# Second attention: where the probabilities are normalised, and how wide the value products are

**Trace summary.** How to read it: one execution, slowest core, us unless ns; L and a number is a source line. 1 busy time by engine, 2 the same in 40 slices (tenths; PEclk the granted TensorE clock), 3 DMA queues, 4 the chain that set the end, 5 groups by cost and what they waited for, 6 DMA issues and landing times.

```text
span 655.1 us, 9529 instructions; the slowest of 8 cores (645.8 to 655.1 us)
## 1 busy us (share of the span) xinstructions
PE 593.3 (91%) x3453; PEld 484.1 (74%) x3453; DVE 396.7 (61%) x914; ACT 281.9 (43%) x601; POOL 337.8 (52%) x256
## 2 busy tenths in 40 slices
PE   6699999889997996899999789799998998999986
PEld 6588887867765664788887668689887877889765
DVE  4145103566674805433332777989897989898854
ACT  4433334224463661533332335546443554455440
POOL 3399654110133251397663643767675758575411
PEclk9999999877897998999999989899998999999999
DMA  8532300085362223622200541222332332322000
GB/s 257 156 97 96 98 0 2 22 132 112 57 101 56 58 41 75 225 97 97 80 17 1 197 142 48 81 83 65 97 88 86 85 98 80 97 83 65 0 1 33
DMA packets 29870, 54.12 MB, mean 83 GB/s; under 512 B 9408, under 2 KB 10432, under 8 KB 29696
## 3 DMA queue, kind: packets, MB, share of 16 engines
q1 hardware_dynamic: 29824, 53.51, 30.1%
HBM read 44.65 MB, written 0.52 MB: 69 GB/s over the span
## 4 chain that ended last, share of the span: by engine, by line
PE 60%; DVE 19%; DMA 6%; ACT 6%; issue 5%; SPq 3%; POOL 0%; DVEq 0%; ACTq 0%; POOLq 0%
PE ps L586 17%; PE ps L601 10%; PE ps L1767 5%; PE ps L1685 3%; DVE r_p L1842 3%; ACT r_p L1937 3%; PE ps L1102 3%; DMA hb<-in_deq_b 3%; PE ps L1698 3%; PE ps L1792 3%; PE ps L1729 2%; PE ps L1121 2%; PE ps L1076 2%; PE ps L883 2%; DVE ps L1186 2%
## 5 line engine op out<-in xcount | busy, mean ns | idle before, releaser
L711 DVE SCALAR_TENSOR_TENSOR f_h<-ps,f_bias,f_silu 128x512 f32<-128x512 f32 (+1 forms) x24 | 16.8, 705 | 123.4 <-ACT f_silu L686 123.4
L586 PE MATMUL ps<-xh,f_hi 128*128 128x512 f32 (+1 forms) x192 | 72.5, 377 | 4.6 <-DVE xl L402 4.6
L586 PE MATMUL ps<-xh,f_lo 128*128 128x512 f32 (+1 forms) x192 | 72.3, 377 | 0.0
L586 PE MATMUL ps<-xl,f_hi 128*128 128x512 f32 (+1 forms) x192 | 72.2, 376 | 0.0
L1186 DVE CUSTOM_DVE_ANT_0 ps<-ps,a_causal 128x512 f32<-128x512 f32 (+3 forms) x128 | 58.8, 522 | 21.5 <-PE ps L1076 21.4
L735 POOL TENSOR_TENSOR f_lo<-f_raw,f_hi 128x1024 fp32r<-128x1024 f32 x22 | 53.7, 2439 | 28.9 <-ACT f_hi L650 28.3
L1664 POOL TENSOR_TENSOR r_al<-r_raw,r_ah 128x512 fp32r<-128x512 f32 x40 | 53.6, 1358 | 15.2 <-ACT r_ah L1655 11.8
L2027 POOL TENSOR_TENSOR r_t<-r_t,r_sw 128x512 f32<-128x512 f32 x22 | 28.5, 1298 | 62.2 <-DVE r_sw L1877 62.2
L1280 ACT ACTIVATE a_p<-ps 128x512 f32<-128x512 f32 (+1 forms) x96 | 44.2, 527 | 32.0 <-PE ps L1104 31.7
L1842 DVE TENSOR_SCALAR r_p<-r_p,r_inv 128x512 f32<-128x512 f32 x64 | 56.0, 916 | 1.1
L762 POOL TENSOR_TENSOR f_hl<-f_h,f_hh 128x512 fp32r<-128x512 f32 (+1 forms) x24 | 30.1, 1258 | 50.4 <-ACT f_hh L691 50.2
(11 more groups left out here) (188 smaller groups left out, 1761.2 us busy)
## 6 DMA issues: line engine op xcount, KB each, us to landing
r_raw<-in_at_w SPq DMA_DIRECT2D x80, 256.0 KB, 2.8
f_raw<-in_ffn_w SPq DMA_DIRECT2D x18, 769.0 KB, 4.6
a_raw<-in_at_w SPq DMA_DIRECT2D x10, 256.0 KB, 5.7
a_q<-a_qh SPq DMA_DIRECT2D x16, 128.0 KB, 4.3
x<-in_x SPq DMA_DIRECT2D x4, 256.0 KB, 5.2
a_k<-a_kh SPq DMA_DIRECT2D x16, 64.0 KB, 2.6
a_q<-a_ql SPq DMA_DIRECT2D x8, 128.0 KB, 5.1
a_oc<-a_o SPq DMA_DIRECT2D x8, 128.0 KB, 2.6
```

The source lines that it names most:

```text
L586: last = self.nc.tensor.matmul(pr.ps[:, bank, tok], w[buf][:, cols], x[:, c, tok], start=(c == 0 and a == 0), stop=(c == C - 1 and a == 2))
```

**Starting point.**

| | before |
|---|---|
| time, median of 3 runs | 655.46 us (654.59 to 657.42) |
| profiled execution, span of its slowest core | 655.1 us |
| spans of its 8 cores | 645.8 to 655.1 us |
| mean granted TensorE clock of the cores | 0.961 to 0.974 |
| TensorE busy | 593.3 us (91%) |
| VectorE busy | 396.7 us (61%) |
| ScalarE busy | 281.9 us (43%) |
| GpSimd busy | 337.8 us (52%) |
| VectorE's multiplications by the inverse sums | 56.0 us, 64 instructions |

**Computes.**

```python
def _L1_attn_ref(x, wq, wk, wv, wo):        # H, KV, HD, HID = 32, 8, 128, 512
    q = (x @ wq).reshape(B, T, H, HD).transpose(0, 2, 1, 3)
    k = (x @ wk).reshape(B, T, KV, HD).transpose(0, 2, 1, 3)
    v = (x @ wv).reshape(B, T, KV, HD).transpose(0, 2, 1, 3)
    q = q * cos + _rotate_half(q) * sin
    k = k * cos + _rotate_half(k) * sin
    k, v = jnp.repeat(k, 4, axis=1), jnp.repeat(v, 4, axis=1)
    scores = jnp.einsum('bhtd,bhsd->bhts', q, k) * (1.0 / np.sqrt(HD))
    scores = jnp.where(jnp.tril(jnp.ones((T, T), dtype=bool)), scores, -jnp.inf)
    att = jax.nn.softmax(scores, axis=-1)
    out = jnp.einsum('bhts,bhsd->bhtd', att, v)
    return out.transpose(0, 2, 1, 3).reshape(B, T, H * HD) @ wo
```

**Patch.** The multiplication of the exponentials by their inverse sums goes from VectorE (a tensor_scalar) to ScalarE (an activation with Copy and a scale per partition). VectorE keeps the inversion. In ScalarE's order it stands after the cast of the last rotated fill and ahead of the fetch of the new one. The value products of key tile k = 0 to 3 were 512, 512, 256 and 256 columns wide (both heads of the pair); they become 512, 384, 256 and 128, the columns of queries that can see that key tile.

```diff
--- before.py
+++ after.py
@@ -1759,10 +1759,9 @@
         both = pr.ps[:, self.O, :].rearrange("p (h n) -> p h n", h=2)
         for k in range(TB):
             d = slice(HD1 * (g % 2), HD1 * (g % 2) + HD1)
-            if k < 2:
-                ph, pl, out = pr.r_pah[:, k, :, :], pr.r_pal[:, k, :, :], both
-            else:
-                ph, pl, out = pr.r_pbh[:, k - 2, :, :], pr.r_pbl[:, k - 2, :, :], both[:, :, P:2 * P]
+            ph, pl = (pr.r_pah, pr.r_pal) if k < 2 else (pr.r_pbh, pr.r_pbl)
+            reached = slice(OWN * (k % 2), OWNQ if k < 2 else P)
+            ph, pl, out = ph[:, k % 2, :, reached], pl[:, k % 2, :, reached], both[:, :, OWN * k:OWNQ]
             for a, v, p in ((0, pr.r_vh, ph), (1, pr.r_vl, ph), (2, pr.r_vh, pl)):
                 last = nc.tensor.matmul(out, v[:, g // 2 % 2, k, d], p, start=(k == 0 and a == 0),
                                         stop=(k == TB - 1 and a == 2))
@@ -1832,14 +1831,10 @@
             self.nc.vector.tensor_tensor_reduce(scored, scored, pr.r_causal[:, SEQ - wide:], -1.0, 3e38, ALU.add,
                                                 ALU.min, pr.r_nmax[:, par, t:t + 1]).then_inc(self.max, 1)
 
-    def normalise(self, dve, h):
-        pr, nc, par = self.pr, self.nc, h % 2
+    def invert(self, dve, h):
+        pr, par = self.pr, h % 2
         dve.wait_ge(self.exp, 2 * h + 2)
-        nc.vector.reciprocal(pr.r_inv[:, par, :], pr.r_sum[:, par, :]).then_inc(self.inv, 1)
-        dve.wait_ge(self.inv, h + 1)
-        for t, at, wide in ((1, 2 * P, SEQ), (0, 0, 2 * P)):
-            p = pr.r_p[:, par, at:at + wide]
-            nc.vector.tensor_scalar(p, p, pr.r_inv[:, par, t:t + 1], None, ALU.mult).then_inc(self.prob, 1)
+        self.nc.vector.reciprocal(pr.r_inv[:, par, :], pr.r_sum[:, par, :]).then_inc(self.inv, 1)
 
     def turned_views(self, h):
 
@@ -1900,7 +1895,7 @@
         self.take(dve, ("v", 0, 1))
         self.maxima(dve, 0)
         self.take(dve, ("q", 1))
-        self.normalise(dve, 0)
+        self.invert(dve, 0)
         for h in range(H1):
             if h % 2 == 0 and h:
                 self.out_lo(dve, h // 2 - 1)
@@ -1908,7 +1903,7 @@
                 self.maxima(dve, h + 1)
             self.probs_lo(dve, h)
             if h + 1 < H1:
-                self.normalise(dve, h + 1)
+                self.invert(dve, h + 1)
             if h == 0:
 
                 self.take(dve, ("k", 1))
@@ -1937,6 +1932,14 @@
             self.nc.scalar.activation(pr.r_p[:, par, at:at + wide], pr.ps[:, bank, 0:wide], ACT.Exp,
                                       bias=pr.r_nmax[:, par, t:t + 1], scale=-1.0,
                                       accum_out=pr.r_sum[:, par, t:t + 1]).then_inc(self.exp, 1)
+
+    def normalise(self, act, h):
+
+        pr, par = self.pr, h % 2
+        act.wait_ge(self.inv, h + 1)
+        for t, at, wide in ((1, 2 * P, SEQ), (0, 0, 2 * P)):
+            p = pr.r_p[:, par, at:at + wide]
+            self.nc.scalar.activation(p, p, ACT.Copy, scale=pr.r_inv[:, par, t:t + 1]).then_inc(self.prob, 1)
 
     def probs_hi(self, act, h):
         for n, (src, hi, _) in enumerate(self.turned_views(h)):
@@ -2001,6 +2004,7 @@
         for piece in PIECES_AHEAD[PIECES_FREE + 2:]:
             self.split_hi(act, piece, nc.scalar.copy, self.w_hi_act)
         self.rotated_hi(act, ("q", 1))
+        self.normalise(act, 0)
         for h in range(H1):
             if h % 2 == 0 and h:
                 self.out_hi(act, h // 2 - 1)
@@ -2013,6 +2017,8 @@
                 self.fetch(act, ("k", 1))
             if h - 1 in self.fill_of_step:
                 self.rotated_hi(act, self.fill_of_step[h - 1])
+            if h + 1 < H1:
+                self.normalise(act, h + 1)
             if h in self.fill_of_step:
                 self.fetch(act, self.fill_of_step[h])
         self.out_hi(act, H1 // 2 - 1)
```

**Estimate beforehand.** TensorE was taken to set the pace in the second attention, with VectorE close behind. The terms -7 - 2.5 - 2.6 + 1.5 = -10.6 us, rounded to -9.5, gave 646 us, range 638 to 653.5.

**Outcome.** New time over old: 0.987, so faster.

| | before | after |
|---|---|---|
| time, median of 4 runs each | 655.03 us (653.79 to 657.42) | 646.54 us (645.08 to 648.83) |
| profiled execution, span of its slowest core | 655.1 us | 643.3 us |
| VectorE busy | 396.7 us | 355.9 us |
| ScalarE busy | 281.9 us | 314.7 us |
| TensorE busy | 593.3 us | 585.4 us |

The ratio is 0.987, 95% interval 0.9837 to 0.9904: 8.5 us or 1.3% faster, a small gain but clear of the noise. Some executions of every kernel here are some per cent longer because a group of cores ran at a lower clock, and the ratios leave them out; those of the experiments are to the kernel before in the same session, whose other 16 runs have a median of 656.39 us.

What follows compares the result with a forecast made beforehand.

Steps and rivals of the forecast that it cites:

- TensorE paces the stage, VectorE is close behind: Second attention, 440 to 600 us: TensorE busy 151.35 and VectorE 141.65 of 160 us, ScalarE only 79.12.
- 59 us and a quarter: Second attention: two multiplications per head, 1.83 us, leave VectorE; 59 us in all 32 heads, about a quarter of its load.
- 7 us of TensorE's idle time and 2 to 3 us of its clock come back, 9.5 in all: Second attention: 7 us of TensorE's waiting for VectorE's queue returns, plus 2 to 3 us from a clock falling less often.
- The drop that the prediction started from: Second attention's first 40 us: TensorE loses 6.0 us there, where the granted clock is 0.91.
- ScalarE has room for 1.0 us more per head: Second attention: ScalarE's two added passes take an estimated 1.0 us per head, 32 us, which it has room for.
- The feared outcome: ScalarE's order: waiting multiplications delay fetches and casts, half a microsecond in 20 heads, 10 us, about 663 us; slower 0.06.
- In the last heads the chain gets 1.5 us longer: Last heads: the multiplication lies on the chain; VectorE's 0.76 us becomes 1.0 us and a handover, some 1.5 us in all.
- The narrower products give 2.6 us, all on the bottleneck: TensorE's value products: 384 columns instead of 512 save 0.16 us per pair, x 16 = 2.6 us; 128 columns save nothing.
- VectorE's other operations stretch in the multiplications' place, worth 1.1 us: VectorE, second attention: other operations may stretch instead, so the sum of -10.6 us was rounded to -9.5.

**Why the prediction was right, and where a term was off.**

**Main cause.** The kernel got 8.5 us faster (655.03 to 646.54) because VectorE lost 56.0 us of multiplications, and TensorE had been waiting for VectorE's queue in the second attention. Below, the stage is that attention, from its first score product to its last output product; the loop is its middle, where later heads are still projected, and the tail its last heads. With the multiplication alone moved to ScalarE and the value products as wide as before, the stage went from 236.9 to 228.4 us; the whole change brings it to 227.5. When about as much unneeded work was put back on VectorE, with everything else as in the new kernel, the time was 656.51 us, a ratio of 1.0007 (0.9974 to 1.004) to the old one. It is the load taken off one engine, not the place the work went to.

TensorE's waits in the loop of the old kernel (total us, times, longest) are all for VectorE, 9.2 of the 9.3 us in which it is shown idle, and most are those of the key projection for a value tile that VectorE has not yet taken out of the PSUM bank they share:

```profile
PE ps L1685 <- DVE r_vl L1869: 6.4, 6, 1.8
PE ps L1698 <- DVE r_t L1876: 1.5, 2, 0.7
PE ps L1741 <- DVE r_p L1842: 1.3, 2, 0.6
```

With the move alone the first of them is 4.2 us; with the unneeded work put back it is 9.3.

**TensorE paces the stage, VectorE is close behind** (151.35 and 141.65 of 160 us busy): right, and the second half of it was the heavier. With TensorE's work cut by itself, by the narrower products, and VectorE's load left, the stage got 1.8 us shorter and the whole time did not change by what can be measured (ratio 0.998, 0.9947 to 1.0013); TensorE's idle time in the loop rose from 9.3 to 10.8 us. The multiplications were 56.0 of the 203.5 us that VectorE was busy in the stage, 28%, where the prediction has 59 us and a quarter.

**7 us of TensorE's idle time and 2 to 3 us of its clock come back, 9.5 in all**: the sum nearly held, its parts less well. The loop of the stage became 8.9 us shorter with the move alone (173.0 to 164.1). Shown idle time fell there by 4.9 us (9.3 to 4.4), not by 7, and ahead of the loop it rose by 1.1. The clock was worth at most 1.4 us: before, the granted clock was 0.83 over one stretch, 490 to 500 us, behind two waits for VectorE of 0.63 and 1.80 us. The first half of the 12 key products in it started 0.43 us apart, at the level of 1.2 GHz, and not 0.23 us as at 2.4 GHz, and the 12 took 4.46 us where they take 3.06 at full clock. In the loop of the new kernel the granted clock is 1.00. The drop that the prediction started from, 0.91 between 400 and 440 us, cost nothing in the end. The stretches of two cores of the old kernel, core 1 and then core 4 (busy time of TensorE, its weight loads, VectorE, ScalarE and GpSimd, then the granted clock):

```profile
400.00:440.00 40.00, 35.01 (x211) 30.81 (x210) 35.87 (x74) 21.24 (x52) 27.38 (x21) 0.91 0.24 68
```

```profile
400.00:440.00 40.00, 32.90 (x214) 28.86 (x213) 36.47 (x72) 21.31 (x52) 28.24 (x22) 1.00 0.24 71
```

One had the lower clock and the other did not, and their stages took 236.8 and 236.9 us: core 4 was 1.9 us faster ahead of the loop and 2.0 slower in it. A slower TensorE there only filled time in which it would have waited for VectorE. Where VectorE's queue was out of the way, the same difference seems to count: in a single run with the wide products and the value tile taken ahead of the casts, the one core with a clock of 1.00 at the start of the stage needed 223.1 us for it, the five with 0.94 needed 224.6 to 225.0. The other 2.6 us or so of the loop's 8.9 are shown as less busy time; a likely reason, argued and not shown, is that a product of 512 columns is shown for 0.39 us while the next starts 0.23 us after it, so that a stop of up to 0.16 us never appears as idle time.

**ScalarE has room for 1.0 us more per head**: right. Its two passes took 1.13 us per head, and a kernel that leaves out the multiplication altogether had a loop no shorter (165.1 to 165.9 us against 164.2). The feared outcome, that multiplications waiting in ScalarE's order hold up the fetches behind them and make 663 us, did not come: ScalarE was idle for 2.4 us ahead of these passes, in all 32 heads together.

**In the last heads the chain gets 1.5 us longer**: the size was off. With the move alone the tail grew from 36.6 or 36.7 to 36.9 or 37.0 us, 0.3 us. The prediction priced VectorE's pair of multiplications at the 0.76 us that it takes with GpSimd quiet; but at 610.90 us, with GpSimd at work, the pair took 1.78 us on the chain. The pairs in the chain of the old kernel and then of the new one, where ScalarE's take 1.13 us each time (start, us, what):

```profile
610.90 1.78 DVE r_p L1842 x2
...
621.25 0.76 DVE r_p L1842 x2
```

```profile
609.13 1.13 ACT r_p L1942 x2
...
618.63 1.13 ACT r_p L1942 x2
```

**The narrower products give 2.6 us, all on the bottleneck**: the step that failed. The products themselves did as forecast. The 12 of a pair of heads take 1.87 us instead of 2.11; 384 columns cost 61 ns less than 512, and the three of 128 columns take 0.29 us instead of the 0.35 of three of 256, of which the next score product gives 0.05 back (it is followed after 0.28 us instead of 0.23). What holds a product of 128 columns at the time of one of 256 was not tested. But of the stage only 0.9 us went (228.4 to 227.5), all of it in the last heads; the loop stayed at 164.1 and 164.2 us. "All on the bottleneck" was not so. The key projection after them waits for VectorE to take the value tile out of the shared PSUM bank, and VectorE first made two or three weight casts, three of them for 4.00 us at the longest wait. With that one step put ahead of the casts, in one run each with narrow and with wide products and on their cores at full clock, the waits of the key projections vanished (5.1 us in the new kernel), the loop fell from 164.2 to 159.4 us, and the narrowing was worth 225.0 - 222.7 = 2.3 us of the stage, 1.2 in the loop and 0.9 in the tail, close to the 2.6 forecast.

**VectorE's other operations stretch in the multiplications' place, worth 1.1 us**: the direction was right. A cast of 128 x 512 elements took 0.41 us or up to 1.5 us; the six of the value weights were at 0.41 us by their median before and at 1.51 after, and all casts together rose from 39.3 to 54.7 us. The long ones overlap GpSimd's subtractions of 1.3 to 1.5 us. The Trainium skill, page "SBUF — State Buffer", section "Who interferes with whom", says that a copy, a cast or a tensor_scalar on VectorE can run in a mode that takes the port pair shared with GpSimd, and that whichever comes first keeps it for its whole instruction while the other fully blocks. These durations agree: of 66 casts 53 took 0.41 to 0.43 us and 13 took 1.48 to 1.51 before; after, 31 took 0.42 to 0.43, 24 took 1.44 to 1.53, and the 11 between (most at 0.67 to 0.69) are what a shorter rest of a GpSimd operation would leave. No run here took GpSimd's work away.

The total of 646 us forecast and 646.54 measured is closer than its terms, and that closeness is luck: +1.5 us for the tail was +0.3, and -2.6 for the products was -0.9, two misses of opposite sign.

**What to carry to other kernels.**

When the engine that looks like the bottleneck is 95% busy and a second one 89%, price the change by the second as well: here cutting TensorE's work took 1.8 us off the stage, and cutting VectorE's 8.5 us. Work taken off the pacing engine counts only where the next wait on its path does not end later than it; look for an operation that frees a shared PSUM bank and stands behind unrelated work in another engine's order. A test for such a cause is to put the removed load back as work nobody needs: if the gain goes, it was the load.

**What the runs showed of the hardware.**

Casts that take 0.41 us at their shortest and up to 1.5 us beside GpSimd mean that emptying VectorE's order does not free all the time it seems to: 56.0 us of multiplications left and 15.4 us came back as longer casts.

With VectorE taking the value tile ahead of its casts, TensorE's loop has almost no idle time left (1.55 of 159.4 us), and on four of the eight cores of that run, two of each die, the granted clock stood at 0.81 from 420 to 530 us. The loop of one of them, with a mean of 0.88:

```profile
424.00:594.30 170.30, 170.19 (x1027) 155.97 (x1027) 119.30 (x267) 108.05 (x252) 114.26 (x89) 0.88 0.31 87
```

Its loop took 170.3 us with no idle time, against 159.4 us on the cores at full clock. Two cores of that chip were at a mean clock of 0.924 and 0.931 over the whole kernel before too, so whether the denser loop brings the lower clock on is open; nothing here tests it.
